# First projection of a hybrid block: high parts first, with the start of three engines reordered

### Which function is being tuned?

```python
x = x + attn_a(layernorm(x), Wqkv, bqkv, Wout, bout, slopes)
x = x + ffn(layernorm(x), w_up_q, w_up_scale, ..., w_down_lora_b)
x = x + attn_b(layernorm(x), Wq, bq, ..., rand_matrix)
x = x + ffn(layernorm(x), w_up_q, w_up_scale, ..., w_down_lora_b)

# attn_a, start: x is (4, 512, 256), 16 heads of 16
qkv = (x @ Wqkv + bqkv).reshape(B, N, 3, H, hd)
...
scores = einsum('bhid,bhjd->bhij', qb, kb) * intra_decay
# ffn: 4-bit weights plus a low-rank term
w = (q.astype(float32) - 7.5) * repeat(scale, 64, axis=1)
y = x @ w.T + b + x @ lora_a @ lora_b
```

### Which lines change?

GpSimd waits for all four normalised tiles before it starts on the low parts, and makes the two for the keys first. ScalarE copies the first half's features between the two weight copies. The key projection runs all products of high parts, for both halves, and then the low weights for 512 tokens at once. The table comes in two transfers, the four 128-column masks behind the 4-bit weights. Two more warm-up matmuls stand before the transposes and between their halves.

```diff
-            sp.dma_start(cst[:, C_DELTA:C_ALL], table[:, C_DELTA:C_ALL]).then_inc(s["table_in"], 16)
+            sp.dma_start(cst[:, C_HEAD:C_ALL], table[:, C_HEAD:C_ALL]).then_inc(s["table_in"], 16)
             sp.dma_start(lora_f, lora).then_inc(s["lora_in"], 16)
             sp.dma_start(vec[:], cols).then_inc(s["vec_in"], 16)
             sp.dma_start(up_f[:].bitcast(I32), up_q).then_inc(s["up_in"], 16)
+            sp.dma_start(cst[:, C_DELTA:C_HEAD], table[:, C_DELTA:C_HEAD]).then_inc(s["masks_in"], 16)
             sp.dma_start(row[:], rows.partition_broadcast(P)).then_inc(s["row_in"], 16)
...
+            pool.wait_ge(s["xn0"], SLOTS)
             qkv_low(0, D, 2 * D)
+            qkv_low(1, D, 2 * D)
             qkv_low(0, 0, D)
-            qkv_low(1, D, 2 * D)
             qkv_low(1, 0, D)
...
+            pool.wait_ge(s["masks_in"], 16)
             causal(0)
...
             act.wait_ge(s["qkv_in0"], 16)
             act.activation(qkv_hi[:, 0, :], qkv_f[:, 0, :], ACT.Copy).then_inc(s["qkv_hi"], 1)
-            act.wait_ge(s["qkv_in1"], 16)
-            act.activation(qkv_hi[:, 1, :], qkv_f[:, 1, :], ACT.Copy).then_inc(s["qkv_hi"], 1)
-
             for half in range(2):
                 act.wait_ge(s["tr0"], half + 1)
                 act.activation(xT_hi[:, :, half * 2 * P:(half + 1) * 2 * P], features(T[half]), ACT.Copy).then_inc(s["hi0"], 1)
+                if half == 0:
+                    act.wait_ge(s["qkv_in1"], 16)
+                    act.activation(qkv_hi[:, 1, :], qkv_f[:, 1, :], ACT.Copy).then_inc(s["qkv_hi"], 1)
...
             act.wait_ge(s["table_in"], 16)
+            act.wait_ge(s["masks_in"], 16)
             act.wait_ge(s["slopes_neg"], 2)
...
             def states_begin():
 
+                dve.wait_ge(s["masks_in"], 16)
...
             keep_busy(O[0], WARM_START, v_pad[:, 0].rearrange("p h c -> p (h c)"))
+            keep_busy(O[0], 1, v_pad[:, 0, 0:HG].rearrange("p h c -> p (h c)"))
             pe.wait_ge(s["ident_in"], 16)
             transposes("0", T[0], (0, 1), 0)
+            keep_busy(O[0], 1)
             transposes("0", T[1], (2, 3), 0)
...
                 pe.wait_ge(s["hi0"], half + 1)
                 cols_ = slice(half * 2 * P, (half + 1) * 2 * P)
-                for w in (qkv_hi, qkv_lo):
-                    if half == 0 and w is qkv_lo:
-                        pe.wait_ge(s["qkv_lo"], 3)
+                for kt in range(KT):
+                    pe.wait_ge(s["qkv_hi"], kt + 1)
                     for m in range(KT):
-                        for kt in range(KT):
-                            pe.matmul(M[m][:, cols_], w[:, kt, (KT + m) * P:(KT + m + 1) * P], xT_hi[:, kt, cols_],
-                                      start=half == 0 and kt == 0 and w is qkv_hi, stop=False)
+                        pe.matmul(M[m][:, cols_], qkv_hi[:, kt, (KT + m) * P:(KT + m + 1) * P], xT_hi[:, kt, cols_], start=half == 0 and kt == 0, stop=False)
+            for kt in range(KT):
+                pe.wait_ge(s["qkv_lo"], kt + 1)
+                for m in range(KT):
+                    pe.matmul(M[m][:, :], qkv_lo[:, kt, (KT + m) * P:(KT + m + 1) * P], xT_hi[:, kt, :], start=False, stop=False)
             pe.wait_ge(s["lo0"], 2)
```

More of the change, by code:

```diff
@@ L233, in hybrid_block @@
         s = {}
-        for n in ("ident_in table_in x_in0 x_in1 x_in2 qkv_in0 qkv_in1 vec_in row_in lora_in up_in dn_in out_in wb_in wo_in table2_in moved_in0 moved_in1 "
+        for n in ("ident_in table_in masks_in x_in0 x_in1 x_in2 qkv_in0 qkv_in1 vec_in row_in lora_in up_in dn_in out_in wb_in wo_in table2_in moved_in0 moved_in1 "
                   "y_out0 y_out1 lora_hi lora_lo bias_r sel_r slopes_neg exps_small exps decay_ready qkv_hi qkv_lo "
```

### Where does the old version spend its time?

The page is one execution under the profiler, slowest core; times in us unless marked ns, Lnnn a source line. Parts: engine busy times, 40 slices in busy tenths (PEclk is TensorE's granted clock), DMA queues, the critical chain, the costliest instruction groups (busy, mean ns, idle before and its releaser), DMA issues.

```text
span 116.4 us, 2155 instructions; the slowest of 8 cores (115.5 to 116.4 us)
## 1 busy us (share of the span) xinstructions
PE 102.7 (88%) x834; PEld 85.9 (74%) x834; DVE 78.5 (67%) x178; ACT 57.6 (49%) x125; POOL 55.8 (48%) x50
## 2 busy tenths in 40 slices
PE   0945999999979998799999999997687999999990
PEld 0313986995416755389999999996676969799990
DVE  0598264959999779975667753589999656744311
ACT  5134799999933474485332143259903535223200
POOL 7019900962927999797991401506696700000000
PEclk9996579999999999999999999999999999999999
DMA  2999999981000200000000100000000000000011
GB/s 55 236 277 297 315 255 277 319 293 41 3 0 0 82 14 0 0 0 6 0 0 0 45 0 6 0 0 0 0 6 3 3 0 6 0 0 0 0 45 45
DMA packets 2762, 7.65 MB, mean 66 GB/s; under 512 B 448, under 2 KB 1088, under 8 KB 2496
## 3 DMA queue, kind: packets, MB, share of 16 engines
q1 hardware_dynamic: 2608, 7.45, 22.0%
q10 hardware_dynamic: 144, 0.07, 0.2%
HBM read 7.12 MB, written 0.26 MB: 63 GB/s over the span
## 4 chain that ended last, share of the span: by engine, by line
PE 69%; DVE 22%; DMA 4%; issue 2%; ACT 1%; SPq 0%; DVEq 0%
PE bank L1068 9%; PE bank L1070 9%; PE bank L1069 9%; PE bank L1226 5%; DMA xin<-x 4%; PE bank L1108 3%; PE bank L1179 3%; PE bank L1413 3%; DVE v_pad L303 3%; PE bank L1083 2%; DVE rs_t L711 2%; PE bank L1077 2%; DVE xn L730 2%; PE bank L1124 2%; PE bank L1244 2%
## 5 line engine op out<-in xcount | busy, mean ns | idle before, releaser
L1068 PE MATMUL bank<-dn_hi,h_hi 128*128 128x256 f32 x40 | 11.5, 288 | 1.8 <-DVE h_lows L343 1.8
L1226 PE MATMUL bank<-q_heads,kT 128*128 128x512 f32 x24 | 12.1, 605 | 0.8 <-DVE attending L276 0.8
L631 ACT ACTIVATE h_hi<-bank 128x512 fp32r<-128x512 f32 x10 | 6.0, 600 | 10.8 <-PE bank L1070 9.0
L1069 PE MATMUL bank<-dn_hi,h_lows 128*128 128x256 f32 x40 | 11.3, 282 | 0.0
L343 DVE SCALAR_TENSOR_TENSOR h_lows<-bank,h_hi 128x512 fp32r<-128x512 f32 x10 | 6.8, 687 | 6.6 <-ACT h_hi L631 6.6
L1070 PE MATMUL bank<-dn_lo,h_hi 128*128 128x256 f32 x40 | 11.2, 281 | 0.0
L1068 PE MATMUL bank<-xT_hi,up_hi 128*128 128x256 f32 (+1 forms) x36 | 10.1, 280 | 0.0
L1070 PE MATMUL bank<-xT_lo,up_hi 128*128 128x256 f32 (+1 forms) x36 | 10.0, 278 | 0.0
L1069 PE MATMUL bank<-xT_hi,up_lo 128*128 128x256 f32 (+1 forms) x36 | 10.0, 278 | 0.0
L409 POOL TENSOR_TENSOR decay<-decay,cst 128x1024 f32<-128x1024 f32 x2 | 4.8, 2394 | 8.9 <-ACT decay L554 8.9
L1068 PEld LDWEIGHTS bank<-dn_hi,h_hi 128*128 128x128 f32 x40 | 7.5, 188 | 2.0 <-DVE h_lows L343 2.0
(11 more groups left out here) (206 smaller groups left out, 325.2 us busy)
## 6 DMA issues: line engine op xcount, KB each, us to landing
up_f<-up_q SPq DMA_DIRECT2D x1, 1024.0 KB, 12.9
dn_f<-dn_q SPq DMA_DIRECT2D x1, 1024.0 KB, 17.6
wb_f<-wb SPq DMA_DIRECT2D x1, 896.0 KB, 14.0
wb_f<-wqkv SPq DMA_DIRECT2D x2, 384.0 KB, 6.3
attending<-lora SPq DMA_DIRECT2D x1, 768.0 KB, 9.9
row<-rows SPq DMA_DIRECT2D x1, 576.0 KB, 14.0
xin<-x SPq DMA_DIRECT2D x2, 256.0 KB, 3.8
cst<-table SPq DMA_DIRECT2D x1, 372.5 KB, 7.6
```

Source lines behind the costliest of these rows:

```text
L631: act.activation(h_hi[:, ms, cols_], ps, ACT.Relu).then_inc(s[f"h_hi{k}"], 1)
L1068: pe.matmul(ps, a_hi, b_hi, start=start, stop=False)
L1069: pe.matmul(ps, a_lo, b_hi, start=False, stop=False)
L1226: pe.matmul(S[i % 2][:, :], slot_keys(kT[:, g, :], sl), q_heads[:, g, h0:h0 + nh, QSLICE[sl]], start=True, stop=True).then_inc(s["scores_r ...
```

### How fast was the old version?

| what | us |
|---|---|
| time, median of 3 | 118.26 |
| the profiled execution | 118.24 |
| its span on the slowest core | 116.4 |
| TensorE busy in the span | 102.7 |
| VectorE, ScalarE, GpSimd busy | 78.5, 57.6, 55.8 |
| warm-up matmuls (2, as four records), from 2.63 | 3.65 |
| normalisation of tile 0 and of tile 1, each | 0.38, 0.41 |
| selector `sel_r` on GpSimd, from 12.72 | 1.68 |
| first weight part (scale and LoRA product) on TensorE, start | 17.54 |

### Faster or slower?

Change in run time: +0.67%.

The changed kernel takes 119.13 us (median of 20 runs) where the kernel before takes 118.49 us beside it: 1.0067 times as long, 95% interval 1.0046 to 1.0088. The profiled execution took 118.90 us, its span on the slowest core is 117.1 us (116.4 us before). Executions in which one core or a whole die ran far behind the others (here those of 122.90 and 129.14 us) are left out of all ratios and of all mean spans.

A forecast was written before the change was run, and what follows sets the result against it. The prediction took token normalisation, then TensorE, to bound the kernel where the change acts. Of about 1.9 us remaining with a full clock, or 1 us with a low one, it counted 1.7 us: 116.6 us, range 115.8 to 117.6 us.

The forecast's parts named there:

- the normalisation: VectorE's last Newton step falls from 0.71 to about 0.17 us, the last two normalisations from 1.66 to about 0.8 us.
- the clock in the projection: Extra warm-up matmuls keep TensorE's clock up, halving the 3.42 us of the sixteen projection matmuls run at 0.50.
- the LoRA transfer: With 256 KB moved behind the LoRA matrices, at about 300 GB/s, their transfer lands about 0.9 us earlier.
- The LoRA low parts "end near 15.6 us": VectorE's LoRA low parts, needed by TensorE two projections later, end near 15.6 us instead of 16.46 us.
- GpSimd "near 15.5 us": GpSimd's six low parts and selector, 4.40 us and 1.68 us long, end near 15.5 us.
- the 1.9 us expected: Gain remaining where TensorE needs the LoRA low parts: about 1.9 us with a full clock, about 1 us with a low one.
- later results have that slack: ScalarE gains only 0.5 us, as the masks land near 17 us, but its later results can absorb that.
- the 1.7 us forecast for the change: Total gain counted for the whole kernel, giving 116.6 us; faster was given 0.86.
- The named way to slower: Masks land near 20 us; ScalarE's decays and head masks start 2.5 us later, delaying scores: about 119.0 us; slower 0.05.
- The sum: Gains up to TensorE's need of the LoRA low parts, at 17.54 us before, counted as 1.7 us in all: 116.6 us.

### Why was the prediction wrong?

**What the change did.** It made the front of the kernel faster and lost it at one point. TensorE finished the keys and the first queries by 14.8 us, where before it reached the first weight part only at 17.77 us on the slowest core (its weights were loaded from 17.54 us). There it waited until 17.16 us, since VectorE's LoRA low parts ended at 17.02 us instead of 16.46 us. The main cause: these two instructions read two tensors in SBUF, and they and GpSimd's instructions waited for each other. Before, GpSimd was done at 14.40 us on that core and the LoRA parts came behind it, 1.95 us long. The change made GpSimd wait for the normalised tiles (start 9.35 instead of 8.35 us) and brought the LoRA transfer forward, so the two met: 3.73 us for the LoRA parts, 2.67 instead of 1.68 us for the selector. With the selector made on ScalarE they took 1.95 us on all eight cores and the first weight part came at 15.47 to 16.41 us on seven; with GpSimd's part of the change alone undone the kernel took 118.26 us instead of 119.13 us.

**How the turns look.** The first of the two LoRA instructions in the timeline of the slowest core after the change:

```profile
13.28 1.64 DVE L785 SCALAR_TENSOR_TENSOR h_lows<-h_lows,cst,attending 128x1024 fp32r<-128x1024 f32 x1 [1.84 <-ACT h_lows L542]
```

It takes 1.64 us instead of the 1.29 us of the same instruction before, as a low part of GpSimd is under way until 13.85 us. The selector, next in GpSimd's order at 13.80 us, ends at 16.47 us, 1.55 us after that LoRA instruction ends (14.92 us); alone it took 1.68 us. The second LoRA instruction, half as large, takes 2.16 us instead of 0.75 us and ends 0.55 us behind the selector. The Trainium skill, "SBUF — State Buffer", section "Who interferes with whom", says that a VectorE instruction with two SBUF inputs contends with a GpSimd instruction that reads SBUF, and that the one that comes second waits for the other's end; the trace agrees in the order of these ends, though not to the tenth of a microsecond.

**Right: the normalisation.** Forecast were 0.17 us for the Newton step and 0.8 us for the last two tiles, measured 0.16 and 0.74 us.

**Right on most cores: the clock in the projection.** It was forecast to stay up, and was 1.00 from 6.3 to 14.5 us on the slowest core, where before it was 0.50 from 9.9 to 14.5 us. Over that stretch it was 1.00 on seven of eight cores, but before the change already on three. Without the two extra warm-up matmuls it was 1.00 on four cores and 0.50 to 0.72 on the others, and the first weight part came at 16.99 to 17.55 us on all of them.

**Right: the LoRA transfer.** It was forecast to land 0.9 us earlier, and ScalarE's copy of it began 0.95 us earlier on the mean of the cores (1.23 us on the slowest). It gained nothing: with the table in one transfer again, ahead of the LoRA matrices, the kernel took 119.14 us, the change's own time.

**Wrong: the LoRA low parts "end near 15.6 us", GpSimd "near 15.5 us".** This is the step that failed: the LoRA parts ended at 17.02 us and GpSimd's selector at 16.47 us. Both durations were taken over from a core on which the two did not overlap, and laid side by side where they do. The profile before had two warnings. One was read only as a gain: the normalisations and the Newton step were slow exactly while GpSimd worked. The other stood on core 7 of the same execution, where the selector ran from 13.44 to 15.13 us:

```profile
13.86 3.00 DVE L781 SCALAR_TENSOR_TENSOR h_lows<-h_lows,cst,attending 128x1024 fp32r<-128x1024 f32 x2 [2.12 <-ACT h_lows L539]
```

By turns, GpSimd's forecast end of 15.5 us and the 1.95 us behind it give at most 17.4 us. Against TensorE's 17.54 us on the slowest core the measured 17.02 us leaves 0.5 of the 1.9 us expected, and on the other cores, whose first weight part started at 16.88 us on average, nothing.

**Not foreseen: the clock behind the gap.** From 14.8 to 17.1 us TensorE was idle on the slowest core; the clock fell to 0.50, and six matmuls took 0.43 us each instead of 0.23 us, 1.2 us in all. It fell on four of eight cores, whose spans are 116.6 to 117.1 us; the four with 1.00 have 115.8 to 116.3 us. With the gap filled by nine matmuls of no use the clock held, and the kernel took 118.85 us. So on the slowest core the fall is what turned a lost gain into a loss. By the times of whole runs its share is 0.3 us of 0.6 us, with intervals that overlap; by the mean span of the eight cores (116.13 us before, 116.73 with the change, 116.36 with the gap filled) it is 0.4 us of 0.6 us. What the rest divides into is not settled.

**Wrong: ScalarE's "later results have that slack".** With TensorE early (selector on ScalarE, 118.29 us), the chain of waits on a core with timely transfers began at the masks' landing at 16.68 us and ran through ScalarE. With the masks issued ahead of the 4-bit weights as well, the kernel took 117.62 us, 0.8% under the kernel before: about half of the 1.7 us forecast for the change, by two moves that it lacks.

**The named way to slower** was a late landing of the masks, near 20 us. They landed near 17 us, as forecast, and were not the cause: the decays that wait for them started at 16.49 to 17.60 us, where before the change they started at 16.89 to 18.03 us.

**The sum** was also made on one core, the slowest one before, where TensorE came to the first weight part last of all eight (17.77 us; the others stood there at 16.38 to 17.19 us). On two of those, the trace names VectorE's LoRA parts, and not TensorE's own work, as what ended the wait there even before the change.

### What carries over to other kernels?

A duration read where two engines do not overlap is not a price where they do: before transfers and starts are moved, look which VectorE instructions read two SBUF tensors and what GpSimd does in their new place, and add the two up instead of taking the longer. An engine made early ahead of a wait that stays is not just a gain of nothing: on TensorE the gap can lower the clock of the work behind it. Where a change removes one limit, list the other chains that end at the same point with their ends on all cores; here those of TensorE, VectorE with GpSimd, and ScalarE lay close together.

### What did the runs show of the hardware?

VectorE and GpSimd slow each other in both directions. The LoRA parts took 1.95 us alone and, in the changed kernel, 3.00 to 3.73 us with GpSimd at work. There the selector took 1.68 to 1.70 us on the three cores where it started ahead of the first LoRA instruction or within 0.06 us of it, and 2.65 to 2.68 us on the five where that instruction had been under way for 0.19 us or more. A later pair shows the same in the kernel before: VectorE's first state instruction took 0.69 to 0.80 us where it came first and 0.95 to 1.44 us behind GpSimd's decayed queries, and these took 1.28 us where they came first and 1.45 to 1.49 us where they did not.

A gap of 2.4 to 2.6 us in TensorE's work was followed by the 1.2 GHz level on some cores and not on others: core 2 (idle until 17.16 us) was at 0.50 afterwards, core 3 (until 17.10 us) at 1.00. The Trainium skill, "TensorE: Matmul & The Clock Gate", section "What's actually happening", says that the throttled clock is the default state and that activity releases it; the traces agree in so far as nine matmuls of no use in the gap kept 1.00 on the core that had fallen to 0.50.

Filling 1,792 columns from a broadcast takes the same time on ScalarE (1.69 us) as on GpSimd alone (1.68 us), and on ScalarE it left VectorE's LoRA parts at 1.95 us.
